# Attention over query tiles of 64 tokens in place of 128, in a fused transformer layer on eight cores

**Profiler page.** How to read it: one execution, slowest core, us unless ns; L and a number is a source line. 1 busy time by engine, 2 the same in 40 slices (tenths; PEclk the granted TensorE clock), 3 DMA queues, 4 the chain that set the end, 5 groups by cost and what they waited for, 6 DMA issues and landing times.

```text
span 1488.7 us, 23145 instructions; the slowest of 8 cores (1487.7 to 1488.7 us)
## 1 busy us (share of the span) xinstructions
PE 1456.3 (98%) x8702; PEld 693.0 (47%) x8702; DVE 687.3 (46%) x1167; ACT 401.2 (27%) x436; POOL 109.5 (7%) x197
## 2 busy tenths in 40 slices
PE   5899999999999999999999999999999999999997
PEld 2344555555554455444444444444444444444443
DVE  0354777777774265312454222354221354212387
ACT  0102989999991044010000100000001000010022
POOL 7000000000000000111000101000011000111000
PEclk9999999999999999999999999999999999999999
DMA  9970111111129922867204777303776402767122
GB/s 140 179 123 15 30 30 30 21 25 30 30 53 222 198 81 32 136 112 117 43 1 67 112 118 115 56 1 51 120 113 113 72 1 43 117 107 117 29 105 122
DMA packets 40571, 120.13 MB, mean 81 GB/s; under 512 B 3856, under 2 KB 12176, under 8 KB 39056
## 3 DMA queue, kind: packets, MB, share of 16 engines
q0 software_dynamic: 33424, 98.68, 42.0%
q1 hardware_dynamic: 7040, 19.97, 4.1%
HBM read 208.91 MB, written 8.39 MB: 146 GB/s over the span
## 4 chain that ended last, share of the span: by engine, by line
PE 90%; DVE 4%; DMA 2%; issue 1%; POOL 1%; ACT 1%; DVEq 0%; ACTq 0%; POOLq 0%
PE Bk L650 41%; PE Bk L684 15%; PE Po L390 9%; PE Bk L545 7%; PE Pq L403 7%; PE Ps L363 4%; PE Bk L228 3%; PE Bk L235 3%; DMA Xf<-x 2%; DVE X L746 2%; DVE Tmp L743 1%; DVE Stat L599 1%; PE Pt L534 0%; PE Bk L244 0%; ACT ExpT L463 0%
## 5 line engine op out<-in xcount | busy, mean ns | idle before, releaser
L650 PE MATMUL Bk<-Xb,Wg 128*128 128x512 bf16 x1408 | 318.2, 379 | 0.0
L650 PE MATMUL Bk<-Xb,Wu 128*128 128x512 bf16 x1408 | 318.2, 379 | 0.0
L684 PE MATMUL Bk<-Wd,At 128*128 128x512 bf16 x1408 | 304.5, 379 | 0.0
L463 ACT ACTIVATE ExpT<-Ps 128x1024 bf16<-128x1024 f32 x288 | 283.5, 1023 | 29.6 <-PE Ps L363 18.5
L714 DVE SCALAR_TENSOR_TENSOR At<-Bk,Su,Gs 128x512 bf16<-128x512 f32 x88 | 66.1, 751 | 442.2 <-PE Bk L650 439.1
L694 ACT ACTIVATE Gs<-Bk,Sg 128x512 bf16<-128x512 f32 x88 | 60.5, 687 | 763.3 <-PE Bk L650 763.3
L684 PEld LDWEIGHTS Bk<-Wd,At 128*128 128x128 bf16 x1408 | 137.8, 98 | 166.1
L650 PEld LDWEIGHTS Bk<-Xb,Wu 128*128 128x128 bf16 x1408 | 137.7, 98 | 165.9
L650 PEld LDWEIGHTS Bk<-Xb,Wg 128*128 128x128 bf16 x1408 | 137.7, 98 | 165.7
L390 PE MATMUL Po<-ExpT,Vst 64*128 64x512 bf16 (+3 forms) x1536 | 151.3, 323 | 0.8 <-DVE AoT L495 0.6
L403 PE MATMUL Pq<-Xf,Wq 64*128 64x512 bf16 x960 | 130.3, 376 | 0.8 <-ACT Vst L301 0.8
(11 more groups left out here) (65 smaller groups left out, 708.7 us busy)
## 6 DMA issues: line engine op xcount, KB each, us to landing
Wg<-wg POOLq DMA_DIRECT2D x44, 512.0 KB, 10.4
Wu<-wu POOLq DMA_DIRECT2D x44, 512.0 KB, 12.6
Wd<-wd POOLq DMA_DIRECT2D x44, 512.0 KB, 6.9
Wq<-wq POOLq DMA_DIRECT2D x16, 512.0 KB, 6.3
X<-xt SPq DMA_DIRECT2D x4, 2048.0 KB, 66.2
out<-X SPq DMA_DIRECT2D x7, 1024.0 KB, 3.9
Xf<-x POOLq DMA_DIRECT2D x12, 512.0 KB, 54.0
Wo<-wo POOLq DMA_DIRECT2D x3, 2048.0 KB, 28.8
```

Source lines behind the costliest of these rows:

```text
L463: a.activation(ExpT[n % R][:], Ps[n % 2][:], AF.Exp, bias=np.float32(EXPB), scale=np.float32(0.125)).then_inc(s_e, 1)
L650: mm = t.matmul(out[:], w[:, dc * 128:(dc + 1) * 128], Xb[:, dc * NO + th * 512: dc * NO + (th + 1) * 512], start=(dc == 0), stop=(dc == 15))
L684: mm = t.matmul(Bk[4 + k % 4][:], At[s][:, tt * 128:(tt + 1) * 128], Wd[s][:, fq * 512:(fq + 1) * 512], start=(s == 0), stop=(s == GRP - 1))
```

**Starting point.**

- time, median of 3: 1494.17 us
- profiled execution, its own time: 1490.25 us
- its span, slowest core: 1488.7 us (all cores 1487.7 to 1488.7)
- granted TensorE clock, mean per core: 0.997 to 0.998
- busy, share of the span: PE 98%, VectorE 46%, ScalarE 27%
- attention: first to last exponential begins: 137.0 to 453.4 us
- chain of waits: share of PE: 90%
- of it value matmuls (L390), query projection (L403), scores (L363): 9%, 7%, 4%

**Task.**

```python
q = rope(split(x @ Wq)); k = rope(split(x @ Wk)); v = split(x @ Wv)   # 32, 8, 8 heads of 64
scores = einsum('bhqd,bhkd->bhqk', q, repeat(k, 4)) / sqrt(64)
probs = softmax(where(tril(ones(S, S)), scores, -big))
x = layernorm(x + merge(einsum('bhqk,bhkd->bhqd', probs, repeat(v, 4))) @ Wo)
h = silu(lin(x, wq_gate, s_gate)) * lin(x, wq_up, s_up)               # 2048 -> 5632
x = layernorm(x + lin(h, wq_down, s_down))                            # 5632 -> 2048
```

**Patch.** A core's query tiles are 64 tokens, again every other one, and the shift of the even core's keys is 64. Each key chunk of 128 then has exactly one own query tile, in its second half; the diagonal part is 128 keys by 64 queries. Chunk k of a block's diagonal range is seen by 512 - 64 lo columns, lo = 0 to 7, and two such chunks are packed to 512 columns, except for the one with lo = 4, which stands alone with 256. A pair still has 18 units, two of them with half the width: 17 x 512 columns. ScalarE takes the width that a unit has. In block 1 the units with a diagonal come first. Ten units carry a triangle, before six. The dealing tables and the order of work on VectorE are new.

```diff
-for _b, _us in ((0, [[(0, 0)], [(1, 0)], [(2, 1), (6, 3)], [(3, 1), (7, 3)], [(4, 2), (5, 2)]]),
-                (1, [[(_k, 0)] for _k in range(10)] + [[(10, 1), (14, 3)], [(11, 1), (15, 3)],
-                                                       [(12, 2), (13, 2)]])):
+for _b, _us in ((0, [[0], [1, 7], [2, 6], [3, 5], [4]]),
+                (1, [[8], [9, 15], [10, 14], [11, 13], [12]] + [[_k] for _k in range(8)])):
...
-        for _kc, _lo in _us1:
-            _segs.append((_kc, _lo, _o, 512 - 128 * _lo))
...
+        for _kc in _us1:
+            _lo = max(_kc - 8 * _b, 0)
+            _segs.append((_kc, _lo, _o, 512 - 64 * _lo))
+            _o += 512 - 64 * _lo
+        UNITS.append((_b, _segs, [_s[2] // 64 for _s in _segs if _s[0] >= 8 * _b], _o))
...
-PV_AT = {0: (0, (8, 9, 10, 11, 12, 13, 14)), 1: (0, (15, 16, 17)), 2: (1, (16, 17)), 7: (1, (0, 1, 2, 3, 4)),
-         8: (0, (0, 1, 2)), 9: (0, (3, 4)), 14: (0, (5, 6, 7)), 15: (1, (5, 6, 7, 8, 9)),
-         16: (1, (10, 11, 12, 13, 14, 15))}
...
-Q_AT = {1: (0, 1), 3: (1, 5), 4: (5, 8), 5: (8, 12), 6: (12, 16), 9: (16, 18), 10: (18, 21), 11: (21, 25),
+PV_AT = {0: (0, (16, 10, 13, 12, 11, 15, 14, 17)), 1: (1, (13, 17, 16)), 7: (0, (0, 1, 2, 3, 4)),
+         8: (1, (3, 2, 4, 0, 1)), 14: (1, (11, 6, 5, 9)), 15: (0, (5, 7, 6, 9, 8)),
+         16: (1, (7, 12, 14, 10, 15, 8))}
...
+Q_AT = {2: (0, 3), 3: (3, 7), 4: (7, 10), 5: (10, 12), 6: (12, 16), 9: (16, 18), 10: (18, 21), 11: (21, 25),
         12: (25, 29), 13: (29, 32)}
...
-                    "p (s c) -> p s c", c=256)[:, :, 128:256]
-                mm = t.matmul(Pq[b][:].rearrange("p (s c) -> p s c", c=128),
+                    "p (s c) -> p s c", c=128)[:, :, 64:128]
+                mm = t.matmul(Pq[b][:].rearrange("p (s c) -> p s c", c=64),
...
-            a.activation(ExpT[n % R][:], Ps[n % 2][:],
+            width = UNITS[n % NU][3]
+            a.activation(ExpT[n % R][:].rearrange("p (e c) -> p e c", e=2)[:, :, 0:width],
+                         Ps[n % 2][:].rearrange("p (e c) -> p e c", e=2)[:, :, 0:width],
...
-                dve_mask(v, p, 1)
+                dve_mask(v, p, 0)
                 if p >= 1:
                     dve_norm(v, p - 1, 1)
-                dve_mask(v, p, 3)
-                dve_mask(v, p, 4)
+                for u in range(1, 8):
+                    dve_mask(v, p, u)
                 dve_norm(v, p, 0)
+                dve_mask(v, p, 8)
+                dve_mask(v, p, 9)
                 if p < NP - 1:
-                    dve_q_in(v, p + 1, 0, Pq[0][:])
-                dve_mask(v, p, 14)
-                if p < NP - 1:
-                    dve_q_out(v, p + 1, 0)
-                    dve_q_in(v, p + 1, 1, Pq[1][:])
-                dve_mask(v, p, 16)
-                dve_mask(v, p, 17)
-                if p < NP - 1:
-                    dve_q_out(v, p + 1, 1)
+                    for b in range(2):
+                        dve_q_in(v, p + 1, b, Pq[b][:])
+                        dve_q_out(v, p + 1, b)
```

More of the change, by code:

```diff
@@ L24 @@
 NT = 8
+NQT = 16
 GRP = 11
@@ L43 @@
 UNITS = []
-for _b, _us in ((0, [[(0, 0)], [(1, 0)], [(2, 1), (6, 3)], [(3, 1), (7, 3)], [(4, 2), (5, 2)]]),
-                (1, [[(_k, 0)] for _k in range(10)] + [[(10, 1), (14, 3)], [(11, 1), (15, 3)],
-                                                       [(12, 2), (13, 2)]])):
+for _b, _us in ((0, [[0], [1, 7], [2, 6], [3, 5], [4]]),
+                (1, [[8], [9, 15], [10, 14], [11, 13], [12]] + [[_k] for _k in range(8)])):
     for _us1 in _us:
-        _segs, _parts, _o = [], [], 0
-        for _kc, _lo in _us1:
-            _segs.append((_kc, _lo, _o, 512 - 128 * _lo))
[L51 to L54, removed]
+        _segs, _o = [], 0
+        for _kc in _us1:
[3 more added lines that the diff above has]
+        UNITS.append((_b, _segs, [_s[2] // 64 for _s in _segs if _s[0] >= 8 * _b], _o))
 NU = len(UNITS)
@@ L59 @@
 R = 10
-PV_AT = {0: (0, (8, 9, 10, 11, 12, 13, 14)), 1: (0, (15, 16, 17)), 2: (1, (16, 17)), 7: (1, (0, 1, 2, 3, 4)),
-         8: (0, (0, 1, 2)), 9: (0, (3, 4)), 14: (0, (5, 6, 7)), 15: (1, (5, 6, 7, 8, 9)),
-         16: (1, (10, 11, 12, 13, 14, 15))}
-Q_AT = {1: (0, 1), 3: (1, 5), 4: (5, 8), 5: (8, 12), 6: (12, 16), 9: (16, 18), 10: (18, 21), 11: (21, 25),
+PV_AT = {0: (0, (16, 10, 13, 12, 11, 15, 14, 17)), 1: (1, (13, 17, 16)), 7: (0, (0, 1, 2, 3, 4)),
+         8: (1, (3, 2, 4, 0, 1)), 14: (1, (11, 6, 5, 9)), 15: (0, (5, 7, 6, 9, 8)),
+         16: (1, (7, 12, 14, 10, 15, 8))}
+Q_AT = {2: (0, 3), 3: (3, 7), 4: (7, 10), 5: (10, 12), 6: (12, 16), 9: (16, 18), 10: (18, 21), 11: (21, 25),
         12: (25, 29), 13: (29, 32)}
-WO_AT = {3: (0, 4), 4: (4, 7), 5: (7, 11), 6: (11, 12), 9: (12, 14), 10: (14, 17), 11: (17, 21), 12: (21, 25),
+WO_AT = {3: (0, 4), 4: (4, 7), 5: (7, 10), 6: (10, 12), 9: (12, 14), 10: (14, 17), 11: (17, 21), 12: (21, 25),
          13: (25, 28), 14: (28, 30)}
@@ L101, in _own_positions @@
 def _own_positions(half):
-    return np.concatenate([np.arange((2 * s + half) * 128, (2 * s + half + 1) * 128) for s in range(NT)])
+    return np.concatenate([np.arange((2 * s + half) * 64, (2 * s + half + 1) * 64) for s in range(NQT)])
 def build_program():
@@ L121, in build_program @@
     sk_d = nc.dram_tensor("sk", [128, S], F32, kind="ExternalInput").ap()
-    msk_d = nc.dram_tensor("msk", [128, 256], F32, kind="ExternalInput").ap()
+    msk_d = nc.dram_tensor("msk", [128, 128], F32, kind="ExternalInput").ap()
     out_d = nc.dram_tensor("out", [NT, 128, D], F32, kind="ExternalOutput").ap()
@@ L139, in build_program @@
         Ident = at("Ident", 384, 128, BF16)
-        Msk = at("Msk", 640, 256, BF16)
+        Msk = at("Msk", 640, 128, BF16)
         Stat = at("Stat", 1152, NT * 4 * 6, F32)
@@ L242, in pe_q @@
                 rhs = Xf[:, dc * S + b * 1024: dc * S + (b + 1) * 1024].rearrange(
-                    "p (s c) -> p s c", c=256)[:, :, 128:256]
-                mm = t.matmul(out.rearrange("p (s c) -> p s c", c=128),
+                    "p (s c) -> p s c", c=128)[:, :, 64:128]
+                mm = t.matmul(out.rearrange("p (s c) -> p s c", c=64),
                               Wq[p % 3][:, dc * 128:(dc + 1) * 128], rhs,
@@ L325, in dve_q_in @@
             v.wait_ge(s_q, 2 * p + b + 1)
-            cos = Ck[:, b * 1024:(b + 1) * 1024].rearrange("p (s c) -> p s c", c=256)[:, :, 128:256]
-            dve_rope_in(v, 16 + 2 * p + b, src, cos, 128)
+            cos = Ck[:, b * 1024:(b + 1) * 1024].rearrange("p (s c) -> p s c", c=128)[:, :, 64:128]
+            dve_rope_in(v, 16 + 2 * p + b, src, cos, 64)
         def dve_q_out(v, p, b):
-            sin = Sk[:, b * 1024:(b + 1) * 1024].rearrange("p (s c) -> p s c", c=256)[:, :, 128:256]
-            dve_rope_sin(v, 16 + 2 * p + b, sin, 128)
+            sin = Sk[:, b * 1024:(b + 1) * 1024].rearrange("p (s c) -> p s c", c=128)[:, :, 64:128]
+            dve_rope_sin(v, 16 + 2 * p + b, sin, 64)
             if p >= 2:
@@ L354, in pe_scores @@
         def pe_scores(t, p, u):
-            b, segs, parts = UNITS[u]
+            b, segs, parts, width = UNITS[u]
             n, gp = NU * p + u, p // 4
@@ L364, in pe_scores @@
                                   kT[64 * e:64 * e + 64, gp * S + kc * 128: gp * S + (kc + 1) * 128],
-                                  qT[p % 2][64 * e:64 * e + 64, b * 512 + lo * 128:(b + 1) * 512],
+                                  qT[p % 2][64 * e:64 * e + 64, b * 512 + lo * 64:(b + 1) * 512],
                                   start=True, stop=True)
@@ L389, in pe_pv @@
                         v0 = kc * 768 + gp * 192 + 64 * e
-                        mm = t.matmul(Po[e][:, lo * 128:512], Vst[rows, v0:v0 + 128],
+                        mm = t.matmul(Po[e][:, lo * 64:512], Vst[rows, v0:v0 + 128],
                                       ExpT[n % R][rows, e * 512 + o:e * 512 + o + w],
@@ L474, in dve_mask @@
             step = parts[1] - parts[0] if len(parts) == 2 else 1
-            cols = ExpT[n % R][:].rearrange("p (e i c) -> p e i c", e=2, c=128)[:, :, parts[0]:parts[-1] + 1:step, :]
-            tri = Msk[:, 0:128].unsqueeze(1).unsqueeze(1).to_broadcast([128, 2, len(parts), 128])
+            cols = ExpT[n % R][:].rearrange("p (e i c) -> p e i c", e=2, c=64)[:, :, parts[0]:parts[-1] + 1:step, :]
+            tri = Msk[:, 0:64].unsqueeze(1).unsqueeze(1).to_broadcast([128, 2, len(parts), 64])
             v.tensor_tensor(cols, cols, tri, ALU.mult).then_inc(s_m, 1)
@@ L502, in dve_attn @@
             v.tensor_copy(Vst[:, 0:768].rearrange("p (g e c) -> p g e c", e=3, c=64)[:, :, 1, :],
-                          Msk[:, 128:192].unsqueeze(1).to_broadcast([128, 4, 64])).then_inc(s_one, 1)
+                          Msk[:, 64:128].unsqueeze(1).to_broadcast([128, 4, 64])).then_inc(s_one, 1)
             for p in range(NP):
-                dve_mask(v, p, 1)
+                dve_mask(v, p, 0)
                 if p >= 1:
                     dve_norm(v, p - 1, 1)
-                dve_mask(v, p, 3)
```

(26 more changed lines are left out.)

**Outcome.** The kernel now needs 0.54% less time.

The changed kernel took 1485.29 us, the median of 5 runs (1484.0 to 1486.6), beside 1493.58 us for the kernel before in the same series. The ratio is 0.9946 with a 95% interval of 0.9932 to 0.9959: 8.1 us less, between 6.1 and 10.2. The profiled execution took 1486.6 us, its span is 1485.1 us. Medians count every execution; ratios leave out the few in which one die ran at a lower granted clock and took over 1.5% longer.

The account below looks back on a forecast made before the run. TensorE was taken to bound the attention stage. From 1494.2 us, 10.3 us of removed passes were subtracted and 2.6 us for 64-column pieces added, about 1486.5 us, range 1480 to 1492.

Parts of the forecast that it names:

- TensorE's removed passes: Attention stage: one unit of width less per pair, 3 x 0.215 = 0.645 us, over 16 pairs 10.3 us saved on TensorE.
- ScalarE is not the limit: Attention stage: two of ScalarE's 18 exponentials per pair halve their width, from 1023 ns, so it should not become the limit.
- 2.6 us for pieces of 64 columns: Attention matmuls: if 64-column pieces run no faster than 128-column ones (0.053 us), they lose 0.027 x 6 x 16 = 2.6 us.
- the place where block 0's values begin: Block 0's first value turn, just after the normalization: more masks but an earlier normalization, counted as even, no time added.
- four masks queued behind the normalization: VectorE before block 0's first value turn: at worst all four hold it up, 1.1 us per pair, 17 us, giving 1501 us.
- The allowance that the forecast made: Before block 0's first value turn: the normalization starts about one pass earlier relative to the turn, set against the four masks.
- three pairs of 19.0 us: Attention stage before the change: 54 exponentials in 57 us read as three pairs of 18 units, 19.0 us each.

**Why the prediction was right in its number and wrong in two of its terms.**

The forecast was 1486.5 us, within 1480 to 1492; 1485.29 was measured, ratio 0.9946 (0.9932 to 0.9959) to the kernel before.

**Right: the gain is TensorE's removed passes.** The sum began with one unit (512 columns of scores) less per pair of heads, three passes (two concurrent matmuls over 512 columns each) at 0.215 us, 10.3 us in 16 pairs, on the engine that sets the pace. When the matmuls of the two units with half the width were run twice, with all else as changed, the gain was gone: 1492.65 us, ratio 1.001 to the kernel before, the attention stage 316.9 us beside 308.6. That is the main cause of the outcome: TensorE runs 0.64 us less per pair, and the pair went from 19.45 to 18.92 us. It also shows that the rest of the change, the new order, tables, masks and narrow exponentials, brings nothing in sum where TensorE's passes are as many as before.

**Right: ScalarE is not the limit**, but it is nearer to it than was said. With full width in all exponentials, 0.85 us more per pair, the pair grew from 18.92 to 19.07 us, 2.4 us in all: the scores two units behind each of the two narrow ones then wait for its exponential.

**Wrong: 2.6 us for pieces of 64 columns.** The forecast let such a piece take as long as one of 128. In the trace a pair of concurrent 64-column matmuls was followed by the next after 28 ns (the median), one of 128 after 55. There is no surcharge. The Trainium skill, "TensorEngine Tiling (Array Packing)", section "Performance Considerations", puts an overhead of about 60 cycles on each matmul, so that one with 1 column takes as long as one with 60. The trace agrees as far as it goes: 64 columns still ran at full rate, and no matmul of the attention is narrower.

**Wrong: the place where block 0's values begin was counted as even.** This step, from the scores there to the next ones, lost 0.40 us per pair instead of 0.26, 2.2 us in all. The forecast's concern, four masks queued behind the normalization, was not the reason: with those masks cut to 2 of 64 columns the step still lost 0.40 us (1484.36 us, ratio 0.9957). The reason is in TensorE's queue. Each unit's value matmuls run in two turns. The new table changes the turn between the two blocks of queries and puts a mask on the block's first unit, so four waits stand behind that step's scores instead of two, at 0.106 us each, and the scores are themselves released by an exponential, so that the queue has nothing to hide the waits behind. With three of them put ahead of the scores the step lost 0.25 us, the stage became 2.9 us shorter and the kernel took 1481.34 us, ratio 0.9934. The allowance that the forecast made was right in itself: against the scores the normalization ended 0.18 us earlier than before (0.07 us behind their start, 0.24 before). But the waits had taken its place: the first value matmul came 0.46 us behind the scores, 0.39 before. Another 0.16 us of this step is lost between the units of the turn (0.09 before); its cause was not tried. The Trainium skill, "Advanced Engine Details and Errata", section "Miscellaneous Facts", gives 50 to 100 ns for a sequencer's reading of a semaphore; here each wait took 51 ns, and the next began 106 to 111 ns after its start.

**What balanced.** Among the 18 steps of a pair, numbered from 0 and each begun by one unit's scores, two further losses are new: steps 1 and 16, each a value turn close behind the other turn, lose 0.10 and 0.11 us more per pair. Steps 4 and 17, where the next scores had waited, lose 0.10 and 0.13 less. In sum TensorE loses 0.11 us more per pair, 1.8 us: 10.24 - 1.76 = 8.48 us, beside 8.1 measured and 7.7 forecast. The forecast's 2.6 us stood for the wrong thing and came near the 1.8 us of other losses; that the number fits so well is partly luck. What each of the small steps owes to the order of turns was read from the traces and not tried alone.

**A misreading that cost nothing.** The forecast took 54 exponentials in 57 us for three pairs of 19.0 us. The count holds exponentials cut by the window's edges; from step to step a pair took 19.45 us. The sum did not use it, but the gap to TensorE's 18.35 us of passes would have shown 1.1 us of waits per pair, which is where the rest of the change was decided.

**What to carry to other kernels.**

Where one engine runs a stage without a break, price a change by the passes it takes from that engine, and then look at what its queue must wait for at each step: here 10.2 us of passes came out as 8.5. A wait that is long satisfied still cost its place in the queue here, 0.106 us, when it stood behind something that had just been released; try to put such waits ahead of the work that is gated anyway. Compare the period from step to step and not the busy share: TensorE's row showed 57.00 of 57 us while 1.1 us of each pair was lost.

**What the runs showed of the hardware.**

- Two concurrent 64-row matmuls of 64 columns took 28 ns to the next pair, 128 columns 55, 512 columns 215 to 216: the rate holds down to 64.
- Successive waits in TensorE's queue, ahead of block 0's values, ran 0.106 to 0.111 us apart, 51 ns each, though the work that all four waited for had been done.
- An exponential took 597 ns for 512 columns and 1022 for 1024: halving the width saves 42%.
